# Products with v in pairs of key tiles, the second pair behind the first four scores of the next group of heads

## The edit

The four products of a group are made in two pairs. The first pair stands behind the first twelve scores (eleven in the causal layer), the second pair behind the first four scores of the next group, or of group 0 of the next batch; the products for the text queries ("ot") go with it. Steps are placed by an assumed length of each score and product instead of by their count, and the loads of q and k, the transposes, v and the output projection, which need the second pair, move behind it.

```diff
-    def score_steps(g):
-        out, at = [], 0
-        for j in range(KT):
-            ahead = min(SU, units_of[j][-1] + 5)
-            out += [("s", g, u) for u in range(at, ahead)] + [("av", g, j)]
-            at = max(at, ahead)
-        out += [("s", g, u) for u in range(at, SU)]
-        return out + ([("ot", g)] if TAIL else [])
+    FRONT = KT // 2
+    BEHIND = units_of[FRONT - 1][-1] + (4 if causal else 5)
+
+    def late_products(db, g):
+
+        return [("av", db, g, j) for j in range(FRONT, KT)] + ([("ot", db, g)] if TAIL else [])
+
+    def score_steps(g, first):
+
+        units = [("s", g, u) for u in range(SU)]
+        late = late_products(*((0, g - 1) if g else (-1, G - 1))) if g or not first else []
+        early = [("av", 0, g, j) for j in range(FRONT)]
+        out = [[x] for x in units[0:4]] + ([late] if late else []) + [[x] for x in units[4:BEHIND]] + [early] + \
+            [[x] for x in units[BEHIND:]]
+
+        def length(x):
+            if x[0] == "ot" or x[0] == "s" and score_units[x[2]][0] == "tail":
+                return 0.4
+            j = x[3] if x[0] == "av" else score_units[x[2]][0]
+            part = (KT - j if causal else KT) / KT
+            return 0.2 + 0.7 * part if x[0] == "av" else (0.06 * causal + 0.22 * part) * len(score_units[x[2]][1])
+
+        lasts = [sum(length(x) for x in xs) for xs in out]
+        ends = list(itertools.accumulate(lasts))
+        return [((end - last / 2) / ends[-1], x) for xs, last, end in zip(out, lasts, ends) for x in xs], \
+            (ends[4] / ends[-1] if late else 0.0)
...
-            score = score_steps(k)
-            at = [((i + 0.5) / len(score), x) for i, x in enumerate(score)]
+            at, free = score_steps(k, first)
...
-                put(0, 0.01, ([("load_x",)] if not last or following else []) + ([("load", 0, 3)] if not first else []) +
+                put(0, 0.01, ([("load_x",)] if not last or following else []) +
                     ([("load_res",)] if residual is not None and not first else []))
+                if not first:
+                    put(free, free + 0.01, [("load", 0, 3)])
                 if not first or projected:
-                    put(*((-0.1, 0) if first else (0.01, 0.15)), v_steps())
-                put(0.5 if first else 0.1, 0.51 if first else 0.3,
-                    [("tr", 0, 1)] + (turned(-1, 3) if not first else []))
+                    put(*((-0.1, 0) if first else (free, free + 0.15)), v_steps())
+                put(*((0.5, 0.51) if first else (0.1, 0.2)), [("tr", 0, 1)])
                 if not first:
-                    put(0.3, 0.7, output_steps())
+                    put(free + 0.05, free + 0.15, turned(-1, 3))
+                    put(free + 0.15, 0.9, output_steps())
...
-                put(0.15, 0.3, turned(0, k - 1))
+                put(free + 0.02, free + 0.15, turned(0, k - 1))
...
-                    put(0.3 if k == 1 else 0.0, 0.4 if k == 1 else 0.01, [("load", 1, k - 1)])
+                    put(free, free + 0.01, [("load", 1, k - 1)])
...
-                ("epilogue", turned(-1, 3) + output_steps() + last_sends(EARLY, HELD) + norm_steps() +
+                ("epilogue", late_products(-1, G - 1) + turned(-1, 3) + output_steps() + last_sends(EARLY, HELD) + norm_steps() +
...
-                elif kind == "av" and x[2] == KT - 1:
-
-                    g = x[1]
-                    act.wait_ge(s_av_done, b * (G * KT) + ((g + 1) * KT + KT))
+                elif kind == "av" and x[3] == KT - 1:
+
+                    _, db, g, _ = x
+                    act.wait_ge(s_av_done, b * (G * KT) + (((db * G + g) + 1) * KT + KT))
```

More of the change, by code:

```diff
@@ L8 @@
+import itertools
 from contextlib import ExitStack
@@ L236, in attention_layer, with score_turn @@
     scores = Turns(3, [(n, [x for x in xs if x[0] == "s"]) for n, xs in segments])
+    def score_turn(segment, b, db, g, u):
+        if db < 0:
+            segment, b = {0: "first", NB - 1: "last"}.get(b - 1, "middle"), b - 1
+        return scores.of(segment, b, ("s", g, u))
     def v_turn(segment, b, i):
@@ L631, in handle @@
                 elif kind == "av":
-                    _, g, j = x
+                    _, db, g, j = x
                     for u in units_of[j]:
-                        bank, n = scores.of(segment, b, ("s", g, u))
+                        bank, n = score_turn(segment, b, db, g, u)
                         pe.wait_ge(s_exp[bank], n + 1)
@@ L650, in handle @@
                 elif kind == "ot":
-                    g = x[1]
+                    _, db, g = x
                     for u in (SU - 2, SU - 1):
-                        bank, n = scores.of(segment, b, ("s", g, u))
+                        bank, n = score_turn(segment, b, db, g, u)
                         pe.wait_ge(s_exp[bank], n + 1)
@@ L825, in handle @@
                                              ).then_inc(s_exp[bank], 1)
-                elif kind == "av" and x[2] == KT - 1:
-                    g = x[1]
-                    act.wait_ge(s_av_done, b * (G * KT) + ((g + 1) * KT + KT))
+                elif kind == "av" and x[3] == KT - 1:
+                    _, db, g, _ = x
+                    act.wait_ge(s_av_done, b * (G * KT) + (((db * G + g) + 1) * KT + KT))
                     nc.scalar.copy(o_raw[:, g % 2, 0:S_IMG], ob[:, :]).then_inc(s_o_read, 1)
                 elif kind == "ot":
-                    g = x[1]
+                    g = x[2]
                     act.wait_ge(s_ms_ready[bank], n)
```

## The computation

```python
h = _L0_tok_ref(x, w_qkv, b_qkv, w_out, b_out)          # attention, 4 batches x 512 tokens, 16 heads of 16
h = jnp.concatenate([h, txt], axis=1)                   # 544 tokens
h = h + _L0_attn_ref(_layernorm(h, axis=-1), W1, b1, W2, b2)   # causal attention
h = h + _L0_ffn_ref(_layernorm(h, axis=-1), ...)        # router, top 8 of 32 experts, shared expert

# in both attention layers
logits = jnp.einsum('bhqd,bhkd->bhqk', q, k) / math.sqrt(HEAD_DIM)
attn = jax.nn.softmax(logits, axis=-1)
vals = jnp.einsum('bhqk,bhkd->bhqd', attn, v)
```

## Baseline

| | before |
|---|---|
| median of 3 runs | 1016.71 us (1014.66 to 1020.07) |
| the profiled execution: time, span | 1014.25 us, 1012.4 us |
| PE, DVE, ACT, POOL busy, share of the span | 86%, 56%, 46%, 41% |
| 180 to 250 us (first layer): PE, DVE, ACT busy, granted clock | 67.40, 51.86, 46.04 us of 70, 1.00 |
| 530 to 600 us (causal layer): PE, DVE, ACT busy, granted clock | 60.76, 50.33, 38.27 us of 70, 0.95 |
| PE idle ahead of the causal layer's scores for the maxima, until VectorE had reduced (L1092) | 10.0 us, 14 times |
| PE idle ahead of the causal layer's scores for the maxima, until q and k had landed | 16.9 us, 3 times |

### One profiled run, no edit

The page is one execution under the profiler, slowest core; times in us unless marked ns, Lnnn a source line. Parts: engine busy times, 40 slices in busy tenths (PEclk is TensorE's granted clock), DMA queues, the critical chain, the costliest instruction groups (busy, mean ns, idle before and its releaser), DMA issues.

```text
span 1012.4 us, 16274 instructions
## 1 busy us (share of the span) xinstructions
PE 868.8 (86%) x5538; PEld 467.1 (46%) x5538; DVE 571.0 (56%) x1603; ACT 470.3 (46%) x967; POOL 411.4 (41%) x443
## 2 busy tenths in 40 slices
PE   5789999999997398998898898739959999999970
PEld 2123443433533154665464465425535666666550
DVE  3768768768661466756866978532113333333656
ACT  3166666577585036646446445401104555555400
POOL 4030040030130403023377476676742665666660
PEclk9599999999999579999899899959989999999986
DMA  6718539459253775557486684268345888886979
GB/s 175 153 36 267 136 109 276 118 162 284 57 174 132 184 201 145 164 172 207 142 308 192 194 306 153 95 228 299 130 166 166 254 268 255 266 262 216 317 266 335
DMA packets 127274, 201.69 MB, mean 199 GB/s; under 512 B 16085, under 2 KB 95445, under 8 KB 127189
## 3 DMA queue, kind: packets, MB, share of 16 engines
q1 hardware_dynamic: 113880, 161.58, 53.9%
q0 software_dynamic: 13312, 39.08, 10.6%
HBM read 98.49 MB, written 101.97 MB: 198 GB/s over the span
## 4 chain that ended last, share of the span: by engine, by line
PE 36%; POOL 9%; DVE 8%; issue 5%; DMA 5%; SPq 2%; ACT 1%; DVEq 0%; ACTq 0%; POOLq 0%
PE e_gu L1438 9%; POOL slot_rows L73 6%; PE e_yp L1451 4%; PE a_ob L646 3%; PE a_mx L583 3%; DVE a_masked L1092 3%; PE a_ms L682 3%; PE e_tp L1426 2%; POOL results L1378 2%; PE a_sc L626 2%; PE a_ms L695 2%; PE a_ms L757 2%; DMA a_k_stack<-qk_a 1%; DMA results<-e_y,e_place_of 1%; DVE e_h L1582 1%
## 5 line engine op out<-in xcount | busy, mean ns | idle before, releaser
L1098 DVE TENSOR_REDUCE t_neg_max<-t_mx 128x1 f32<-128x512 f32 x256 | 166.1, 686 | 61.1 <-PE t_mx L583 59.1
L73 POOL DMA_INDIRECT slot_rows<-r_rows,r_slot_of x160 | 151.3, 946 | 93.3 <-issue 46.7
L824 ACT ACTIVATE t_probs<-t_sc 128x512 f32<-128x512 f32 x256 | 135.5, 597 | 44.8 <-PE t_sc L626 44.6
L1092 DVE CUSTOM_DVE_ANT_0 a_masked<-a_mx,a_mask_q 128x128 bf16<-128x128 f32 (+3 forms) x256 | 116.2, 485 | 55.9 <-PE a_mx L583 53.5
L824 ACT ACTIVATE a_probs<-a_sc 128x512 f32<-128x512 f32 (+1 forms) x176 | 89.6, 557 | 73.2 <-PE a_sc L629 72.5
L1438 PE MATMUL e_gu<-e_xgT,e_gate_up 128*128 128x512 f32 x256 | 117.4, 602 | 3.4 <-issue 3.4
L583 PE MATMUL t_mx<-t_k_stack,t_q_stack 96*128 96x512 bf16 x256 | 105.3, 413 | 10.6 <-DVE t_neg_max L1098 5.2
L626 PE MATMUL t_sc<-t_q_stack,t_k_stack 98*128 98x512 bf16 x256 | 92.5, 391 | 6.8 <-ACT t_probs L824 6.1
L1378 POOL DMA_INDIRECT results<-e_y,e_place_of x68 | 69.8, 1026 | 64.7 <-ACT e_y L1506 25.0
L583 PE MATMUL a_mx<-a_k_stack,a_q_stack 96*128 96x128 bf16 (+3 forms) x256 | 69.3, 326 | 28.5 <-DMA a_k_stack<-qk_a 16.9
L1378 POOL DMA_INDIRECT results<-r_rows,e_place_of x60 | 64.5, 1075 | 40.4 <-DMA results<-r_rows,e_place_of 18.0
(11 more groups left out here) (182 smaller groups left out, 1468.2 us busy)
## 6 DMA issues: line engine op xcount, KB each, us to landing
slot_rows<-t_empty SPq DMA_DIRECT2D x32, 640.0 KB, 5.1
e_xg<-slot_rows SPq DMA_DIRECT2D x32, 640.0 KB, 5.0
results<-a_zeros SPq DMA_DIRECT2D x34, 512.0 KB, 5.0
e_gate_up<-in_gate_up SPq DMA_DIRECT2D x32, 256.0 KB, 3.7
e_plane<-results SPq DMA_DIRECT2D x7, 1152.0 KB, 7.2
e_plane<-results SPq DMA_DIRECT2D x7, 1024.0 KB, 10.2
qk_t<-t_qk_part SPq DMA_DIRECT2D x32, 192.0 KB, 2.8
qk_a<-a_qk_part SPq DMA_DIRECT2D x24, 204.0 KB, 2.9
```

What stands on the lines that cost most here:

```text
L73: return pool.indirect_dma_start(slot_rows, bass.IndirectOffsetOnAxis(slot_of[0:w, bb % 2, t, j:j + 1], 0), rows[0:w, bb % 2, t, :], None)
L824: nc.scalar.activation(probs[:, u, 0:w], sc[bank][:, 0:w], ACT.Exp, scale=SCALE).then_inc(s_exp[bank], 1)
L1092: m = nc.vector.tensor_tensor_reduce(masked[:, u % 2, w * n_:w * n_ + w], src[:, w * n_:w * n_ + w], mask_q[:, S_IMG - w:S_IMG], -1.0, 3e3 ...
L1098: nc.vector.tensor_reduce(neg_max[:, g % 2, i, hs[0]:hs[0] + len(hs)], src[:, 0:w * len(hs)].rearrange("p (h k) -> p h k", h=len(hs)), AX. ...
```

## On the chip

Change in run time: +4.9%.

The changed kernel takes 1065.43 us (median of 4 runs, 1064.74 to 1068.19) against 1016.48 us for the kernel before: 1.0487 times as long, 95% interval 1.0459 to 1.0514. It is 49 us slower. The profiled execution has a span of 1063.0 us, against 1012.4 us.

The account below looks back on a forecast made before the run. TensorE was taken to bound the kernel in the first layer. Terms of -2.9 - 2 - 3 + 2 + 1 = -4.9 us gave near 1012 us; predicted 1011.5 us, 8 times in 10 between 1000 and 1023 us.

Parts of the forecast that it names:

- TensorE bounds the first layer and has little slack there: First layer: TensorE is busy 67.40 of 70 us at full clock from 180 to 250 us, VectorE and ScalarE far less.
- Pairing saves the entry into a product: Both layers: half of 128 entries go, 0.09 us each, 5.8 us; counted 2.9 in the first layer, 2 in the causal.
- Four scores of the next group give ScalarE work: Second pair behind four next-group scores: ScalarE works instead of waiting; 3 of 6.1 us of score waits for exponentials saved.
- VectorE runs dry for 0.6 us at a pair: At each pair TensorE is away about 2 us, VectorE's two banks of maxima hold 1.4 us; counted 2 us lost.
- The end of each layer costs half a microsecond: End of each layer: two products behind the last scores cost half a microsecond each, 1 us added.
- The way to the other side: First and causal layer: starved VectorE becomes the limit, later dependents stretch causal chains; 19 us lost against 8 gained, near 1028 us.
- The causal layer has gaps at which the change does not aim: Causal layer: TensorE has more gaps, of many causes (q and k landing, VectorE's reductions), none aimed at by the change.

## Looking back

### Why the prediction was wrong

The main cause of the 49 us: the change lines up TensorE's work so that the short stocks ahead of the other engines (two banks of maxima scores, three of scores) run empty or full, TensorE waits, and its clock falls to half at many of these waits. TensorE idled 24.9 us more in the two attention layers and took 27.1 us more for the same matmuls. With three edits and the rest of the change left in (the pairs opened so that maxima scores come between their products, the projections placed earlier, the score banks dealt on over the edge of a batch), the kernel took 1020.61 us, a ratio of 1.0025 to the kernel before (0.9996 to 1.0053), and the first layer ended 1.5 us earlier than before the change. Alone, each gave back 22, 19 and 6 us, the 6 us uncertain as the intervals overlap; the three sum to 47 and together gave 45.

Only the first of the three takes back a part of the change. The other two change things that stand in the kernel before as well, where they were not tried. Of the change's own parts, the kernel lost 17 us to the one before with single products instead of pairs, 15 us with pairs that stay in their own group and all else as before, and 27 us with all of it but the placing by assumed lengths. No part makes the 49 us alone; they meet.

Point by point:

- *TensorE bounds the first layer and has little slack there.* Right, and the reason why its waits lengthened the layer: 17.6 us more idle and 13.4 us more busy make the 31 us.
- *Pairing saves the entry into a product, 0.09 us each, 4.9 us counted.* The saving is there (64 products of 0.99 us make 63 us, and the page's 68.2 us count records that overlap): two products in a row hold TensorE for 1.85 us, where one alone took 0.99 us, and the busy time of a group's 32 product records is 3.8 us where it was 4.3 us. It bought nothing, as a group in the middle of a batch went from 13.53 to 14.24 us all the same.
- *Four scores of the next group give ScalarE work, 3 us of its waits saved.* This step failed outright. The scores' waits for exponentials went from 6.1 to 15.2 us. I looked at the one product that no longer stands in ScalarE's way and not at the eight scores that now follow each other without a product. Where ScalarE is then at work on a projection, TensorE waits 2.81 us (1.34 us before); with the projections placed earlier these waits were 8.6 us and the kernel took 1046.71 us. Where a batch begins, the last score and the first fell on one bank, 1.10 us of waiting; the last group of a batch took 14.96, 18.02 and 18.06 us in the three batches, and 14.24 us in each with the banks dealt on over the edge.
- *VectorE runs dry for 0.6 us at a pair, 2 us counted.* The mechanism was right, the size was not: the maxima scores' waits for its reductions went from 5.2 to 14.2 us. I charged the slack of VectorE over a stretch (18 us in 70) against it, but most of the slack lies at the edges of batches and not in the groups in their middle, where VectorE is busy 11.1 of 13.5 us. Placing by length put four maxima scores around each block: with the lengths taken out of the change these waits were 7.0 us, and with pairs alone, placed by count, 6.1 us. With the reduction cut to half its columns a middle group took 13.25 us and the kernel 1046.42 us; with the pairs opened, again 13.25 us, and 1043.20 us.
- *The end of each layer costs half a microsecond.* There was no such cost: in both kernels the first layer's last product starts 1.56 us after its last score (317.75 to 319.31 us, and 348.61 to 350.17 us).
- *The clock.* It was missing from the sum, and the slower work is the largest single term: 27 of the 52 us by which the two layers grew in the profiled executions. I had read the granted clock of 1.00 in the first layer as given. By the Trainium skill (TensorE: Matmul & The Clock Gate, Terms) the penalty of throttled time is that time times the share of the clock withheld. By the windows' mean clocks that is an estimate of 301 x 0.05 less 270 x 0.01 = 12 us more in the first layer, near the 13.4 us by which the busy time grew.
- *The way to the other side.* A starved VectorE that limits both layers, with later dependents, was named with 1028 us and left outside the range. A VectorE that starves at the pairs is what the halved reduction and the opened pairs show for the first layer. The price was 0.3 us for each of 64 pairs, half of the 0.6 us that stood beside it, without a reason for the half and with no fall of the clock behind it.
- *The causal layer has gaps at which the change does not aim.* True of its aim, but not of its effect: it is 21.6 us longer. The three edits together gave 12 us back. With them TensorE idles 45.9 us in that layer, less than the 48.2 us of before, and is busy 11.7 us longer at a granted clock of 0.89 against 0.92. One wait of 5.1 us (5.4 us in the changed kernel) comes from transposes moved behind VectorE's routing steps in its queue; undoing that was not tried, and what lowers the clock there stays open.

How much one edit gives depends on what else still makes TensorE wait, and on whether the clock falls. The 1.10 us wait with 0.35 us some 2 us ahead of it stood at three edges in the changed kernel and at three with the projections earlier: the clock fell at three of these six. The wait of 1.1 us without the short one stood at three edges with the reduction halved and at three with the pairs opened: it fell at none. That fits the short wait having a part in it, and six against six cases do not settle it. That sums of single experiments come out as they do is partly this.

### What to carry to other kernels

Where one engine is the bound and feeds others over two or three buffers, look twice at a block of its work that is longer than what those buffers hold (here 1.85 us against two reductions of 0.68 us), at what is crowded around it, and at a row of steps for one consumer that is longer than its banks (here eight scores over three). Moving work over the edge of a loop body puts steps next to each other that never were: check that rotating buffers do not start anew there. And in a stretch at full clock, price each new wait of TensorE with the fall of the clock that may follow; the 1.10 us wait at the edge of a batch cost its group 0.7 us where the clock stayed up and 3.8 us where it fell (14.96 and 18.06 us with it, 14.24 us without).

By the Trainium skill (Perfetto Trace Analysis, Optimization Strategy) the same gap repeating for a stretch on the engine that should be saturated can mean that there are not enough buffers for the next tile. The 0.35 us gap that repeats behind the pairs looks like one of that kind; opening the block took the first layer's waits for VectorE from 11.8 to 2.3 us with the buffers as they were, and no run added a bank.

### What the runs showed that was not expected

- The clock falls at waits much shorter than expected: at 1.10 us, with 0.35 us some 2 us earlier (the window from 276 us at 0.50). The same two waits did not lower it at 120 us of the same kernel, the 1.10 us wait alone did not with the reduction halved, nor did 1.34 us in the kernel before. What decides was not tested.
- A fall lasts: summed over windows of 1 us, each fall in the first layer of the changed kernel lost 1.7 or 3.4 us of full clock, though TensorE was busy for most of it. So a wait of about 1 us can cost another 1.7 to 3.4 us.
- Carrying single products over the edge of a group made the groups in the middle of a batch shorter than those of the kernel before, 13.00 against 13.53 us; the one read in the third batch has no wait for another engine left, where the one before has one of 0.38 us.
